# PSUM banks in the message layer, and attention weights read from PSUM

**Profile.** One profiled execution on the slowest core, in us unless ns is written; L12 is line 12 of the kernel. 1 busy time (PEld: TensorE's weight loads), 2 busy tenths in 40 slices (PEclk: granted clock), 3 DMA queues, 4 the chain that ended last, 5 costly groups with the idle time before them and its releaser, 6 DMA issues. The chain is left out here.

```text
span 3944.0 us, 62606 instructions
## 1 busy us (share of the span) xinstructions
PE 2978.3 (76%) x11602; PEld 1931.6 (49%) x11603; DVE 2995.8 (76%) x6089; ACT 2093.1 (53%) x4688; POOL 2168.2 (55%) x2219
## 2 busy tenths in 40 slices
PE   4788855555586877777745777773589999999898
PEld 3677733333454555555433444541234444444556
DVE  8999855555466999999886777778668888888545
ACT  3799933333314556565126666662147777777321
POOL 2777667777666666666217777770025555555100
PEclk9999977777788999899977777776789999999899
DMA  4003033333325666667324444451246666666500
GB/s 141 7 15 44 21 92 102 105 102 103 82 83 178 195 195 196 190 197 194 70 63 122 123 121 123 119 116 14 104 130 173 177 176 175 178 174 178 140 0 33
DMA packets 286536, 468.36 MB, mean 119 GB/s; under 512 B 103465, under 2 KB 191887, under 8 KB 286329
## 3 DMA queue, kind: packets, MB, share of 16 engines
q0 software_dynamic: 127360, 355.00, 32.3%
q1 hardware_dynamic: 141637, 88.68, 8.8%
q10 hardware_dynamic: 17470, 23.95, 1.8%
HBM read 425.87 MB, written 41.87 MB: 119 GB/s over the span
## 5 line engine op out<-in xcount | busy, mean ns | idle before, releaser
L2074 POOL DMA_INDIRECT x_nodes<-dst_table,m_idx x440 | 416.8, 947 | 587.4 <-ACT m_idx L2082 296.8
L1320 POOL DMA_INDIRECT l_gathered<-xl_table,l_idx x448 | 465.2, 1038 | 254.1 <-issue 135.3
L1320 POOL DMA_INDIRECT l_gathered<-value_key_table,l_idx x448 | 450.6, 1006 | 232.5 <-issue 130.8
L1794 PE MATMUL l_ps_sums<-l_values,l_is_lane 128*128 128x257 f32 x880 | 320.2, 526 | 253.5 <-ACT l_values L1770 253.2
L1187 POOL DMA_INDIRECT l_gathered<-h_table,l_idx x440 | 417.1, 948 | 166.0 <-issue 111.4
L2176 PE MATMUL m_ps_sums<-x_nodes 128*128 128x512 f32 x880 | 467.2, 613 | 6.0 <-ACT x_nodes L2105 4.2
L1456 PE MATMUL l_ps_sums<-l_values,l_is_lane 128*128 128x272 f32 x896 | 354.8, 536 | 102.0 <-DVE sums L1591 53.3
L2163 PE MATMUL m_ps_hidden<-src_parts,m_lane_is 128*128 x880 | 417.7, 556 | 5.1 <-issue 3.7
L554 PE MATMUL ps_place<-place_chunks,place_lanes 128*128 128x440 f32 x1664 | 366.8, 377 | 67.9 <-ACT place_chunks L523 40.3
L1591 DVE TENSOR_TENSOR sums<-sums,l_ps_sums 128x264 f32 (+1 forms) x896 | 377.8, 422 | 48.5 <-PE l_ps_sums L1456 16.4
L1456 PE MATMUL l_ps_sums<-x_nodes 128*128 128x264 f32 x896 | 285.9, 433 | 148.7 <-ACT x_nodes L1343 71.6
(11 more groups left out here) (346 smaller groups left out, 6111.7 us busy)
## 6 DMA issues: line engine op xcount, KB each, us to landing
l_lane_row<-lane_rows_a SPq DMA_DIRECT2D x224, 128.0 KB, 3.4
m_lane_row<-lane_rows SPq DMA_DIRECT2D x88, 160.0 KB, 3.9
l_gathered<-value_key_table,l_idx POOLq DMA_INDIRECT x448, 3.9
l_gathered<-xl_table,l_idx POOLq DMA_INDIRECT x448, 2.8
l_gathered<-h_table,l_idx POOLq DMA_INDIRECT x440
x_nodes<-dst_table,m_idx POOLq DMA_INDIRECT x440, 3.9
x_table<-x_nodes ACTq DMA_DIRECT2D x2, 3328.0 KB, 12.8
value_key_table<-p_slots SPq DMA_DIRECT2D x26, 256.0 KB, 2.0
```

Of the source, the lines that this page charges most:

```text
L1320: pool.indirect_dma_start(gathered[:, c, j, :], None, table, bass.IndirectOffsetOnAxis(idx[:, c, j:j + 1], 0))\
L1794: nc.tensor.matmul(ps_sums[:, G * u + j, 0:width], is_lane[:, u, j, :], values[:, u, j, :], start=True, stop=True).then_inc(s_sums, 1)
L2074: pool.indirect_dma_start(gathered[:, c, :], None, table, bass.IndirectOffsetOnAxis(idx[:, u, j:j + 1], 0))\
```

**Timings so far.**

| | us |
|---|---|
| median of 3 runs | 3945.06 (3942.55 to 3945.48) |
| the profiled execution | 3945.98, span 3944.0 |
| TensorE busy | 2978.3 (76%) |
| VectorE busy | 2995.8 (76%) |
| ScalarE busy | 2093.1 (53%) |
| GpSimd busy | 2168.2 (55%) |
| granted TensorE clock, mean | 0.876 |

**Reference program.**

```python
# L2: attention, one set of 8 weights per edge
logits = leaky_relu(a_src[src] + a_dst[dst], 0.2)
ex = exp(logits - segment_max(logits, dst)[dst])
alpha = ex / segment_sum(ex, dst)[dst]
out = segment_sum(xl[src] * alpha[:, :, None], dst)

# L3: messages of 512 hidden features, summed per node i_idx = src, j_idx = dst
h = relu(concat([node_i, node_j, edge_features]) @ mW1 + mb1)
aggregated = segment_sum(h @ mW2 + mb2, i_idx)
```

**Change tried.** In the last attention layer (`dots` is false) the sums have three PSUM banks instead of four; the bank that is freed holds a second copy of the weights, which ScalarE writes with an activation of its own and from which `weigh` reads. In the message layer the products have four banks instead of five and the sums three instead of two, and TensorE reads the four tile numbers one product earlier, except at the first chunk of a turn of 20.

```diff
-    BANKS = 3 if dots else 4
+    BANKS = 3
-    BANK = ((0, 1, 2, 0), (1, 2, 0, 1)) if dots else ((0, 1, 2, 3), (0, 1, 2, 3))
-    BACK = ((2, 2, 5, 3), (3, 3, 3, 3)) if dots else ((4, 4, 4, 4), (4, 4, 4, 4))
+    BANK = ((0, 1, 2, 0), (1, 2, 0, 1))
+    BACK = ((2, 2, 5, 3), (3, 3, 3, 3))
...
         if not dots:
             ps_ends = tmp.enter_context(nc.psum_tensor(f"{name}_ps_ends", [P, 512], F32))
+            ps_weight = tmp.enter_context(nc.psum_tensor(f"{name}_ps_weight", [P, SG, G, H], F32))
...
-                        nc.scalar.activation(values[:, :, :, D:D + H],
-                                             scores[:, old.v, :, :].rearrange("p (q j) h -> p q j h", q=SG), ACT.Exp,
-                                             scale=scale).then_inc(s_weight, 1)
+                        by_group = scores[:, old.v, :, :].rearrange("p (q j) h -> p q j h", q=SG)
+                        weight = values[:, :, :, D:D + H]
+                        ins = nc.scalar.activation(weight, by_group, ACT.Exp, scale=scale)
+                        if not dots:
+                            ins = nc.scalar.activation(ps_weight[:, :, :, :], by_group, ACT.Exp, scale=scale)
+                        ins.then_inc(s_weight, 1)
...
                 def weigh(block, q):
+                    weight = values[:, q, :, D:D + H] if dots else ps_weight[:, q, :, :]
                     nc.vector.tensor_tensor(
                         values[:, q, :, 0:D].rearrange("p j (h c) -> p j h c", h=H),
                         gathered[:, block.c + q, :, 0:D].rearrange("p j (h c) -> p j h c", h=H),
-                        values[:, q, :, D:D + H].unsqueeze(3).to_broadcast([P, G, H, C]),
+                        weight.unsqueeze(3).to_broadcast([P, G, H, C]),
                         ALU.mult).then_inc(s_values, 1)
...
+    TURN = GROUPS * g5
+    HIDDEN_BANKS, SUM_BANKS = 4, 3
+    SUM_BANK = [m % SUM_BANKS for m in range(TURN - 2)] + [0, 1]
+    SUM_BACK = [2, 2, 5] + [SUM_BANKS] * (TURN - 3)
...
-        ps_hidden = tmp.enter_context(nc.psum_tensor("m_ps_hidden", [P, g5, HID], F32))
-        ps_sums = tmp.enter_context(nc.psum_tensor("m_ps_sums", [P, 2, HID], F32))
+        ps_hidden = tmp.enter_context(nc.psum_tensor("m_ps_hidden", [P, HIDDEN_BANKS, HID], F32))
+        ps_sums = tmp.enter_context(nc.psum_tensor("m_ps_sums", [P, SUM_BANKS, HID], F32))
...
                     if not begin:
-                        pe.wait_ge(s_added, c + 1 - g5)
+                        pe.wait_ge(s_added, c + 1 - HIDDEN_BANKS)
...
-                    if n >= 2:
-                        pe.wait_ge(s_sums, c - 1)
-                    nc.tensor.matmul(ps_sums[:, m % 2, :], is_lane[:, m % ring, :], gathered[:, m % ring, :], start=True,
+                    if n >= SUM_BACK[m]:
+                        pe.wait_ge(s_sums, c - SUM_BACK[m] + 1)
+                    nc.tensor.matmul(ps_sums[:, SUM_BANK[m], :], is_lane[:, m % ring, :], gathered[:, m % ring, :], start=True,
                                      stop=True).then_inc(s_ps_sums, 1)
...
-                            if m % 4 == 0:
+                            if m == 0:
                                 tiles = tile_registers(nc, mybir.EngineType.PE, k.tile_ib, c, 4)
-                            product(c, u % 2, j, tiles[m % 4], first and u == 0)
+                            product(c, m, tiles[m % 4], first and m < HIDDEN_BANKS)
+                            if m % 4 == 3 and m < TURN - 1:
+                                tiles = tile_registers(nc, mybir.EngineType.PE, k.tile_ib, c + 1, 4)
```

More of the change, by code:

```diff
@@ L2013, in message_phase @@
     GROUPS = 4
-    assert NC % (GROUPS * g5) == 0
+    TURN = GROUPS * g5
+    HIDDEN_BANKS, SUM_BANKS = 4, 3
+    SUM_BANK = [m % SUM_BANKS for m in range(TURN - 2)] + [0, 1]
+    SUM_BACK = [2, 2, 5] + [SUM_BANKS] * (TURN - 3)
+    assert NC % TURN == 0
     with ExitStack() as tmp:
@@ L2157, in turn, with product @@
                     ins.then_inc(s_turned, 1)
-                def product(c, u, j, tile, begin):
+                def product(c, m, tile, begin):
+                    u, j = m // g5 % 2, m % g5
+                    hidden = ps_hidden[:, m % HIDDEN_BANKS, :]
                     if not begin:
-                        pe.wait_ge(s_added, c + 1 - g5)
+                        pe.wait_ge(s_added, c + 1 - HIDDEN_BANKS)
                     for part in range(2):
-                        nc.tensor.matmul(ps_hidden[:, j, :], lane_is[:, u, j, :],
+                        nc.tensor.matmul(hidden, lane_is[:, u, j, :],
                                          parts[:, at(tile, 1), part, :].rearrange("p o d -> p (o d)"),
                                          start=(part == 0), stop=False)
-                    nc.tensor.matmul(ps_hidden[:, j, :], attr_turned[:, u, j, :], k.w_attr[:, :],
+                    nc.tensor.matmul(hidden, attr_turned[:, u, j, :], k.w_attr[:, :],
                                      start=False, stop=True).then_inc(s_ps_hidden, 1)
@@ L2187, in groups @@
                             m = u * g5 + j
-                            c = GROUPS * g5 * i + m
-                            if m % 4 == 0:
+                            c = TURN * i + m
+                            if m == 0:
                                 tiles = tile_registers(nc, mybir.EngineType.PE, k.tile_ib, c, 4)
-                            product(c, u % 2, j, tiles[m % 4], first and u == 0)
+                            product(c, m, tiles[m % 4], first and m < HIDDEN_BANKS)
+                            if m % 4 == 3 and m < TURN - 1:
+                                tiles = tile_registers(nc, mybir.EngineType.PE, k.tile_ib, c + 1, 4)
                             if not (first and m < 3):
-                                add(c - 3, (m - 3) % ring, GROUPS * i + (m - 3) // g5, m - 3 if first else ring)
+                                add(c - 3, (m - 3) % TURN, GROUPS * i + (m - 3) // g5, m - 3 if first else TURN)
                             if j == 1 and not (last and u == GROUPS - 1):
@@ L2196, in _ @@
                 rounds_ahead(pe, groups_n // GROUPS, groups)
-                for m in range(ring - 3, ring):
-                    add(NC - ring + m, m, groups_n - 1, ring)
+                for m in range(TURN - 3, TURN):
+                    add(NC - TURN + m, m, groups_n - 1, TURN)
             @block.vector
@@ L2224, in add @@
                     to = tile_ap(sums, tile)
-                    nc.vector.tensor_tensor(to, to, ps_sums[:, m % 2, :], ALU.add).then_inc(s_sums, 1)
+                    nc.vector.tensor_tensor(to, to, ps_sums[:, SUM_BANK[m], :], ALU.add).then_inc(s_sums, 1)
                 def groups(i, first, last):
@@ L2242, in groups @@
                             dve.wait_ge(s_ps_hidden, c + 1)
-                            nc.vector.tensor_tensor(gathered[:, m % ring, :], gathered[:, m % ring, :], ps_hidden[:, j, :],
+                            nc.vector.tensor_tensor(gathered[:, m % ring, :], gathered[:, m % ring, :],
+                                                    ps_hidden[:, m % HIDDEN_BANKS, :],
                                                     ALU.add).then_inc(s_added, 1)
@@ L2247, in groups @@
                                     tiles = tile_registers(nc, mybir.EngineType.DVE, k.tile_ib, c - 4, 4)
-                                add(c - 4, (m - 4) % ring, tiles[m % 4], first and m == 4)
+                                add(c - 4, (m - 4) % TURN, tiles[m % 4], first and m == 4)
                             if j == 1 and not (last and u == GROUPS - 1):
@@ L2256, in _ @@
                 tiles = tile_registers(nc, mybir.EngineType.DVE, k.tile_ib, NC - 4, 4)
-                for m in range(ring - 4, ring):
-                    add(NC - ring + m, m, tiles[m - ring + 4], False)
+                for m in range(TURN - 4, TURN):
+                    add(NC - TURN + m, m, tiles[m - TURN + 4], False)
 @phase
```

**Effect.** The edit saved 1.7% of the run time.

The changed kernel takes 3878.72 us (median of 4 runs, 3875.28 to 3878.94) against 3945.27 us before (median of 4); the ratio is 0.9828 with a 95% interval of 0.9811 to 0.9845. That is 66.6 us faster, where 37 us had been forecast, and outside the forecast range.

What follows compares the result with a forecast made beforehand. GpSimd's issue of the gathers was taken to bound the last attention layer. From 3945 us, -33 us there and -4 us in the message layer gave 3908 us, with 3895 to 3928 us at 8 in 10.

Steps and rivals of the forecast that it cites:

- The third sums bank: Message layer: a third bank for the sums buys almost nothing, TensorE having waited 0.2 us in all for the two.
- Four product banks cost nothing: Message layer: four product banks instead of five cost nothing, as the sum matmul just ahead already needs that addition done.
- Loading tile numbers a chunk ahead: Message layer: earlier loads can take away small gaps inside a turn; given -4 us.
- The gap of 1.01 us: Message layer, before a product's weights: taken to be at a turn's first chunk, where the load stays in place.
- the gathers freed from the weighing: Last attention layer: weights in PSUM stop the weighing delaying GpSimd's gathers, removing up to 41 us.
- The weighing itself: Last attention layer: VectorE's weighing should stay near 1.2 us with its weights in PSUM.
- what is given back: Last attention layer: costs of the second exponential, 9 us at most, and the lost bank, a few microseconds; net about -33 us.
- the second exponential: Last attention layer: about 0.31 us each, delays weighing and freeing of the gather ring, 9 us at most, partly hidden.
- the lost bank: Last attention layer: three banks instead of four tie TensorE closer to VectorE's additions, put at a few microseconds.
- The strongest way to the other side: Attention gathers' excess has another source, none of 41 us returns, costs 9 and 3 us: about 3957 us; slower 0.07.

**Why the prediction missed the size.**

The main cause of the measured gain is the third PSUM bank for the sums of the message layer: with it the layer took 41 us less, of 67 for the kernel, and the forecast gave it nothing. The attention layer gave 28 us, where 33 had been forecast.

**The third sums bank: wrong, and the step that failed.** The forecast said that it "buys almost nothing, for TensorE waited 0.2 us in all for the two". With two sums banks put back, and all else as changed, the kernel took 3922.0 us instead of 3878.7 and the message layer 767.4 us instead of 726.5. The 0.2 us were the time that the profile put down to VectorE's addition. A sum matmul waits for two things, its chunk's maximum with zero from ScalarE and an empty bank from VectorE, and the profile names whichever engine's instruction ended last near the start. Here that was ScalarE's, 31.4 us in 131 waits, but it was working on a later chunk: the maximum that the sum needed had ended 3.3 us or more before, while the bank was emptied 0.12 us before the sum began, in 130 of these waits and in 356 of the layer's 438 sums that need one emptied. So the profile did hold most of the time, under ScalarE's name. The rest was 6.6 us under no name, gaps too short to be listed as waits, and the turns' first chunks.

What bound the layer was a loop over two chunks. TensorE's sum waits for a bank; VectorE empties that bank only behind its addition of a later product; and that product is computed only after an earlier sum. The loop took 3.26 us for two chunks, 1.63 us each, and more at other places of a turn of 20 chunks, in the mean 1.725 us. That VectorE's smaller operations lengthen it there was argued from the timeline and not tried. TensorE alone needs 1.56 us, or 1.89 us with the transposes; with three banks the mean is 1.631 us. That the loop, and not the number of banks as such, was the cause is shown by two banks with VectorE's two additions in the other order: the layer took 723.8 us, as short as with three. The durations of this loop were all in the trace of before; the forecast did not add them up.

One part is not explained by these durations. At a turn's first chunk the interval was 2.01 us instead of 1.56, some 10 of the 41 us over 22 turns, with TensorE's next weights 1.01 us behind the sum's and no wait noted. With three banks, and with two and VectorE's order turned round, that gap was 0.24 us, so it needs the late sum ahead of it. The program's loop closes there and a load of tile numbers stands there, in every kernel here; which of the two fills the gap stays open.

**Four product banks cost nothing: right.** With two sums banks and the old place of the loads, four product banks gave 767.4 us for the layer, five 767.8 us. The sum matmul ahead of a product already needs the addition that frees the product's bank.

**Loading tile numbers a chunk ahead, given -4 us for the layer: wrong, it is nothing that can be measured.** With the loads back in their old place the kernel took 3881.6 us and the layer 726.4 us. The gap of 1.01 us was at a turn's first chunk, as the forecast took it to be, but it did not stay with the load there: with three sums banks it is 0.24 us.

**Attention, the gathers freed from the weighing, up to 41 us: right.** GpSimd bound the stage: its gathers, their issue and its waits for room in the gather ring fill all of it. Their mean fell from 1038 to 949 ns, and first to last gather fell from 613.5 to 586.0 us. With the weighing alone reading SBUF again, nothing else changed, the gathers were back at 1025 ns, the stage at 628.2 us and the kernel at 3918.5 us: the one operand is worth 42 us of the stage. The weighing itself stayed at 1.2 us, as said. The Trainium skill, in "SBUF — State Buffer", section "Who interferes with whom", says that a VectorE instruction with two SBUF inputs contends with a GpSimd instruction that reads SBUF, and that one with at most one SBUF input, outside VectorE's 2-port modes, does not. If a gather counts as such a reader, these runs agree: a gather that began with two weighings took 1.98 us with both operands in SBUF, and 0.94 us with one in PSUM.

**Attention, what is given back: too small by about 7 us.** The forecast took 8 us off the 41 us, for at most 9 us of the second exponential, partly hidden, and a few microseconds for the lost bank. With the weights in SBUF, the stage was 9 us longer than before with only the bank taken away, and another 6 us longer with the second exponential too, each to about 3 us. So 15 us of the 42 us were given back and the layer came out at -28 us instead of -33. The bank, put at a few microseconds, is the term that was mis-sized. With it alone lost, GpSimd's waits for room in the ring grew from 14 to 32 us, and TensorE's waits for VectorE's additions doubled, from 53 to 105 us. In the changed kernel, with the weights in PSUM, these are 31 and 60 us: the price shows in GpSimd's waits.

**The strongest way to the other side** (the gathers' excess has another source) did not happen: with the one operand back in SBUF the gathers were slow again, at 1025 ns. The forecast's 3957 us for it are 3945 + 9 + 3 and leave out the 4 us given to the message layer.

So -28 us and -41 us, with some 2 us elsewhere, make -70.5 us by the two profiled spans, and the medians differ by 66.6 us, where -33 and -4 had been forecast.

**What to carry to other kernels.**

When a wait has several conditions, do not take the profile's name for its releaser as proof that the others were free: find in the program which instruction each semaphore stands for, and look at whether the waiting one starts a fixed short time behind it, every time. Where two engines pass buffers to and fro, add up the loop, the durations plus the handovers, divide it by the chunks that it spans, and compare that with the busiest engine alone; the cure can be one more buffer or, for nothing, the order in which an engine frees and fills. And where GpSimd's gathers set the pace, look at VectorE operations that read two SBUF operands beside them: moving one to PSUM was worth 42 us here, less the 15 us that the copy and the bank cost.

**What the runs showed of the hardware.**

Reading one operand of a 128x1024 multiplication from PSUM instead of SBUF left its own time as it was, 1215 against 1222 ns, but took the delay off the gathers: 0.94 us beside it instead of 1.5 to 2.0 us. Four reads of four tile numbers in a turn of 20 chunks can stand in either place, ahead of TensorE's product or one product earlier, with no measurable difference: with two sums banks the layer took 767.4 us in both, with three 726.5 and 726.4 us. What they cost wherever they stand was not tried. And a late matmul can cost more than its own wait: behind the late sum, the gap ahead of a turn's first product was 1.01 us, and 0.24 us where the sum was not late.
